# Clearing two mask rows per head pair from a small block of zeros instead of from zero rows of the same stack

## What was changed

The destination stays: partitions 3, 35, 67 and 99 of the query stack, 8 pairs by 512 values each. The source was another four partitions of the same stack (7, 39, 71 and 103), which hold zeros; it becomes the first four partitions of the tile `ZERO` (512 bf16 zeros per partition, read as 256 fp32), repeated 16 times. The destination is written as 16 stretches of 256 values per partition.

```diff
         def u_zr(en, e, beta, par, k, banks, prev):
             if en == "sp":
                 after(e, "f_st", beta, 19)
-                e.dma_start(QS[par][MROW:P:32, :, :], QS[par][MROW + 4:P:32, :, :]).then_inc(s_zero, 16)
+                e.dma_start(QS[par][MROW:P:32, :, :].rearrange("p a (i s) -> p (a i) s", i=2),
+                            ZERO[0:4, :].bitcast(FP32).rearrange("p (o s) -> p o s", o=1).to_broadcast([4, 2 * PAIRS, 256]))\
+                 .then_inc(s_zero, 16)
```

## The program it belongs to

```python
x  = L0_attn_x                                  # (16, 512, 256)
xn = _layernorm(x, axis=-1)
# attention: q, k, v = xn Wq^T, xn Wk^T, xn Wv^T, 16 heads of 16
scores = jnp.einsum('bhsd,bhtd->bhst', q, k)
scores = jnp.where(mask, -jnp.inf, scores)      # causal
attn = jax.nn.softmax(scores / sqrt(D), axis=-1)
out = jnp.einsum('bhst,bhtd->bhsd', attn, v)
s = jnp.einsum('bse,fe->bsf', out, Wo)
# ffn: weights are integers / 127
h = jax.nn.silu(gate) * up
g = _silu(jnp.einsum('bsh,dh->bsd', h, wd))
return x + s * g
```

## Where the time went without the edit

| | |
|---|---|
| median of 3 runs | 947.55 us (945.36 to 948.08) |
| the profiled execution | 947.55 us, its span 945.8 us |
| PE busy | 914.8 us, 97% of the span |
| DVE busy | 707.2 us, 75% |
| ACT busy | 585.8 us, 62% |
| POOL busy | 495.1 us, 52% |
| share of PE in the chain that ended last | 91% |
| DMA queue q1 | 84400 packets, 132.47 MB, 41.8% of 16 engines |
| the zero copy (L481) | 16 issues of 64 KB, 0.57 us each on SP's queue |
| start-up fill of a whole stack's bias rows from the zeros (L653) | 512 KB, 8.7 us from issue to landing |

### One profiled run, no edit

How to read it: one execution, slowest core, us unless ns; L and a number is a source line. 1 busy time by engine, 2 the same in 40 slices (tenths; PEclk the granted TensorE clock), 3 DMA queues, 4 the chain that set the end, 5 groups by cost and what they waited for, 6 DMA issues and landing times.

```text
span 945.8 us, 22760 instructions
## 1 busy us (share of the span) xinstructions
PE 914.8 (97%) x9065; PEld 685.6 (72%) x9065; DVE 707.2 (75%) x950; ACT 585.8 (62%) x796; POOL 495.1 (52%) x681
## 2 busy tenths in 40 slices
PE   3999999999999999999999999999999999999995
PEld 2777767776868777686877868777786867768654
DVE  5985868778696887868788786877778697776823
ACT  5356664757576675756657575665757557575771
POOL 4253553736456464645636455473745547364553
PEclk9999999999999999999999999999999999999999
DMA  6704235353353534535343453534345253543323
GB/s 221 213 25 170 84 116 169 100 198 132 134 164 127 170 106 179 154 125 171 129 151 126 170 152 117 176 132 158 130 148 162 104 185 120 175 131 135 118 93 98
DMA packets 84507, 133.97 MB, mean 142 GB/s; under 512 B 13680, under 2 KB 34928, under 8 KB 84336
## 3 DMA queue, kind: packets, MB, share of 16 engines
q1 hardware_dynamic: 84400, 132.47, 41.8%
HBM read 53.22 MB, written 25.75 MB: 83 GB/s over the span
## 4 chain that ended last, share of the span: by engine, by line
PE 91%; DVE 2%; DMA 2%; POOL 2%; issue 1%; ACT 1%; SPq 0%; POOLq 0%; ACTq 0%; DVEq 0%
PE bank L194 48%; PE values L525 15%; PE bank L434 12%; PE bank L492 11%; PE bank L447 4%; DMA o_reciprocals<-scratch_r 1%; ACT probs L500 1%; DVE row_max L457 1%; PE bank L463 1%; POOL o_compact L566 1%; PE bank L668 0%; DMA scratch_r<-sum_reciprocals 0%; DVE x_in L259 0%; DVE xt_lo L279 0%; DMA sums<-scratch_o 0%
## 5 line engine op out<-in xcount | busy, mean ns | idle before, releaser
L457 DVE TENSOR_REDUCE row_max<-bank 128x2 f32<-128x768 f32 (+3 forms) x352 | 384.9, 1124 | 63.5 <-PE bank L447 60.3
L500 ACT ACTIVATE probs<-bank 128x1024 f32<-128x1024 f32 x320 | 320.4, 1026 | 122.2 <-PE bank L492 120.8
L507 POOL TENSOR_SCALAR_AFFINE_SELECT probs<-probs 128x256 f32<-128x256 f32 (+1 forms) x448 | 194.0, 450 | 275.1 <-ACT probs L500 274.1
L525 PE MATMUL values<-probs,v 128*17 128x512 f32 (+3 forms) x2048 | 166.2, 436 | 0.9 <-POOL probs L507 0.9
L393 POOL TENSOR_TENSOR h_lo<-gated,h_hi 128x512 fp32r<-128x512 f32 x96 | 124.6, 1298 | 74.8 <-ACT h_hi L390 72.7
L434 PE MATMUL bank<-k_stack,q_stack 64*128 64x128 f32 (+3 forms) x1024 | 155.3, 363 | 1.5 <-DVE row_max L457 1.2
L492 PE MATMUL bank<-q_stack,k_stack 64*128 64x512 f32 (+3 forms) x1024 | 142.2, 350 | 1.3 <-DVE row_max L457 0.7
L434 PEld LDWEIGHTS bank<-k_stack,q_stack 64*128 64x128 f32 x1024 | 83.1, 186 | 66.9 <-issue 30.4
L492 PEld LDWEIGHTS bank<-q_stack,k_stack 64*128 64x128 f32 x1024 | 82.9, 186 | 39.1 <-issue 17.3
L366 DVE SCALAR_TENSOR_TENSOR gated<-gated,bank 128x512 f32<-128x512 f32 x96 | 65.8, 685 | 55.4 <-ACT gated L363 55.4
L194 PE MATMUL bank<-xt_hi,wg_hi 128*128 128x256 f32 x384 | 99.3, 293 | 1.6 <-DVE gated L379 1.6
(11 more groups left out here) (123 smaller groups left out, 1624.4 us busy)
## 6 DMA issues: line engine op xcount, KB each, us to landing
k_stack<-qk_hi SPq DMA_DIRECT2D x64, 256.0 KB, 2.5
q_stack<-qk_hi SPq DMA_DIRECT2D x64, 256.0 KB, 2.5
scratch_o<-o SPq DMA_DIRECT2D x64, 256.0 KB, 2.2
x_again<-x SPq DMA_DIRECT2D x16, 512.0 KB, 4.7
k_stack<-qk_lo SPq DMA_DIRECT2D x32, 256.0 KB, 2.5
q_stack<-qk_lo SPq DMA_DIRECT2D x32, 256.0 KB, 2.6
o_compact<-scratch_o SPq DMA_DIRECT2D x32, 256.0 KB
o_reciprocals<-scratch_r SPq DMA_DIRECT2D x32, 256.0 KB
```

What stands on the lines that cost most here:

```text
L457: signal(e.tensor_reduce(rows, scores, axis=AX.X, op=ALU.max), "d_sm")
L500: signal(e.activation(PR[:, (SCORES * beta + k) % SLOTS, :, :], both(banks), ACT.Exp, scale=SCALE_S), "d_ex")
L507: last = e.affine_select(out=diag, in_=diag, compare_op=ALU.is_ge, fill=0.0, base=0, pattern=[[0, many], [1, P]], channel_multiplier=-1)
L525: last = nc.tensor.matmul(PVB[32 * c:32 * c + VW, j * P:S], V[par][:, j, 4 * g + c, :], PR[:, (SCORES * beta + 5 * g + kind) % SLOTS, pari ...
```

## On the chip

The edit cost 0.72% of the run time.

| | before | after |
|---|---|---|
| median | 947.38 us (945.36 to 948.08, 6 runs) | 954.27 us (951.81 to 956.25, 6 runs) |
| ratio, 95% interval | | 1.0072 (1.0057 to 1.0087) |
| span of the profiled execution | 945.8 us | 954.3 us |
| PE share of the chain that ended last | 91% | 81% |
| POOL's wait for the reciprocals, 16 times | 28.6 us | 43.9 us |

The kernel became 0.7% slower, 6.9 us by the medians. The period comes from the copy's issues on SP's queue (273.52 to 831.27 us before, 272.64 to 837.20 after). Ten periods hold 6.8 us more. The profiled pair lies 8.5 us apart; 1.4 us of that are after the last copy, where the granted clock of the last 16 us was 0.71 (0.86 before) and the closing product took 3.93 us for 18 matmuls. The ten periods alone account for the 6.9 us of the medians, so I do not count this to the cause.

A forecast was written before the change was run, and what follows sets the result against it. The prediction took the matrix engine as the bound. 14 middle images give 0 and the tail gains 0.3 us: 947.55 - 0.3 is 947.2 us, range 945.0 to 949.0.

The forecast's parts named there:

- What bounds the kernel: Between 120 and 930 us the matrix engine bounds: PE busy 804.16 of 810 us, POOL 438.17, DMA share 0.42.
- the direction of the copy's own time: Zero copy, per image: four 16 KB rows may hold the reciprocal load back 0.7 to 1.2 us; 64 stretches spread better.
- 14 images give 0: Middle images: an earlier reciprocal load gains 0 us, as POOL idles nearly half and PE waits for nothing hanging on it.
- The strongest way to slower: Short stretches slower, reciprocals 2 us later, masks late, PE loses 0.3 us in 15 images: about 952 us; slower, chance 0.05.
- the copy acts through the transfer issued behind it: On the DMA queue, the change can move only the reciprocal load right behind the copy; POOL's multiply needs that load.
- The gain in the tail: Last reciprocal load, on the path in the tail: at most 0.67 us gained, 0.3 us counted.

## Afterwards

### Why the prediction was wrong

The forecast was 947.2 us and no change, within 945.0 to 949.0; 954.27 us were measured, a ratio of 1.0072 (1.0057 to 1.0087). The copy of zeros became twice as long, mainly because its source rows are neighbours now. It held back the load of the reciprocals behind it, and the matrix engine lost 0.7 us in each image.

**What bounds the kernel was right, but it hid the risk.** The prediction took the matrix engine as the bound, and it was: it idled 0.05 us of the 550 us between 280 and 830 us before the change. After it, it idled 4.99 us of the same stretch.

**The step that failed first: the direction of the copy's own time.** The prediction said that 64 short stretches "can spread that work better" than four long rows, so that the transfer behind them would come earlier. No row stood behind that. The copy went from 1.4 us (four packets of 1.23 us) to 2.9 us (64 packets of 0.15 us), and POOL's multiply started 6.0 us after the issue of the reciprocals instead of 4.8 (medians of 12 images). The short packets did not spread: as with the four long rows, at most four of them were in flight at once in 11 of 12 copies (five in the other). With long rows from neighbouring partitions the packets show the holding back directly: half of the reciprocals' rows moved only as the copy's packets ended.

**The main cause is where the zeros are read from: four neighbouring partitions (0 to 3) instead of four that lie 32 apart.** With the same 64 pieces read from partitions 3, 35, 67 and 99 the kernel took 946.61 us, ratio 0.9983 (0.997 to 0.9997) to the kernel before: the whole loss was gone. With the long rows of before read from partitions 4 to 7 it took 950.43 us, 1.0035 (1.0021 to 1.0048): the place alone costs. The four kernels make a square (the last row was timed against its own runs of the kernel before, 947.4 us):

| source rows | pieces | copy, us | issue of reciprocals to multiply, us | period, us | time, us |
|---|---|---|---|---|---|
| 32 apart | 4 of 16 KB (before) | 1.4 | 4.8 | 55.77 | 947.5 |
| 32 apart | 64 of 1 KB | 1.8 | 5.1 | 55.72 | 946.6 |
| neighbours | 4 of 16 KB | 2.5 | 5.5 | 56.01 | 950.4 |
| neighbours | 64 of 1 KB (the change) | 2.9 | 6.0 | 56.46 | 954.3 |

The copy's length adds up: 1.1 us for the place, 0.4 us for the cut. The time does not: the cut alone costs nothing, the place alone 2.9 us, both 6.8 us, since the first part of the delay falls into spare time. Measured from the same matmul of each image, the multiply starts 0.3, 0.9 and 1.3 us later than before in the three other kernels (medians of 11 images), and the mask that follows it on POOL had 1.03 us to spare before. The second route, over ACT and DVE, had less: with the long rows from neighbouring partitions ten images lost 2.3 us, 1.3 at the scores that wait for the bank and 0.5 at the value product.

The Trainium skill, "SBUF — State Buffer", section "Door 1: The DMA port swizzle", states that partitions 0 to 3 share one DMA port, and partitions 4 to 7 another, and gives 27.6 GB/s for a transfer that reaches only partitions 0 to 3. An estimate from that page is 64 KB / 27.6 GB/s = 2.4 us, and half of it for 3, 35, 67 and 99 or for 7, 39, 71 and 103, each of which it puts on two ports. The copies of 2.5 and 2.9 us against 1.4 and 1.8 agree in size. The 1.6 us of the copy issued behind the reciprocals does not fit it, and no run here tells one port from mere nearness.

The same skill, "DMA: Bandwidth & Descriptors", section "Why a DMA increments its semaphore by 16 and not by 1", says that a transfer is given to the largest number of DMA engines, up to 16, that divides the slowest dimension of both its sides, and on SyncE's queue to the lowest-numbered ones. That makes four for the copy, with its 4 partitions, and eight for the reciprocals, read as 8 heads into 128 partitions. The trace agrees: with the long rows from neighbouring partitions, the reciprocals moved 64 rows beside the copy and 64 after it, four at a time in either half.

**The step that failed second: "14 images give 0".** The prediction held that a delay of the reciprocals reaches nothing in the images of the middle, as POOL (GpSimd) is idle for nearly half of the time, 438.17 us busy of 810, and the matrix engine waits for nothing that hangs on it. But what counts is the one causal mask that POOL applies to the exponentials right behind the multiply. In the image near 440 us it ended 1.17 us ahead of the value product that needs it (1.03 us in the median). The multiply came 1.26 us later, which used that up, and the product, now 0.15 us behind the mask's end, started 0.25 us late. A bank freed late by way of ACT (ScalarE) and DVE (VectorE) cost 0.19 us more in that image. Over ten images the period grew from 55.77 to 56.46 us, 6.8 us in all. The strongest way to slower that the prediction named was this one (reciprocals late, masks late behind the multiply, PE losing 0.3 us per image, 952 us). It was held to be unlikely, and it is what happened: the multiply came 1.3 us later and not 2 us, and the loss per image was 0.7 and not 0.3 us.

**That the copy acts through the transfer issued behind it was right.** The prediction named this as what the change can move. In the changed kernel 6.6 of the 6.8 us that ten images lost stand at two matmul groups that wait for work behind the multiply: the value product, and the scores that need the late bank. With the copy's code unchanged, but issued behind the reciprocals, the kernel took 944.77 us, ratio 0.9977 (0.9968 to 0.9987). That run alone does not prove it, since the swap also issued the load 1.64 us earlier in the image, ahead of a wait, and the copy took 1.6 us there instead of 2.9.

**The gain in the tail did not come.** The prediction counted 0.3 us for a shorter hold of the last reciprocal load. That load held the chain for 4.13 us before and 4.26 us after; the zero copy there is issued behind it. No run took the copy away, so how long the long rows of before held the load back is not measured.

### What to carry to other kernels

A small DMA that nobody waits for still has a price: the transfer issued right behind it. Look up who waits for that one, and how much time its engine's next instruction has to spare; that number, here 1.03 us in the median, and not the engine's busy share, says when the matrix engine begins to idle. When a tiny block is used as a source for a DMA, take its rows from partitions as far apart as the destination's, and issue such a housekeeping copy, with the wait ahead of it, behind the load that is on the path.

### What the runs showed of the hardware that was not expected

- Reading four rows from neighbouring partitions took 2.5 us for 64 KB where rows 32 apart took 1.4 us, in packets of the same size and number (1.90 and 1.23 us each).
- Cutting four rows of 16 KB into 64 pieces of 1 KB repeated from one source added 0.4 us, in either place. Read from neighbouring rows, at most four pieces were in flight at once in 11 of 12 copies, as with the long rows.
- The same 64 pieces from neighbouring partitions took 1.6 us instead of 2.9 us when they were issued behind the reciprocals. That is left open.
- The copy's packets began 1.9 us after its issue, and two transfers of one queue overlapped: with the long rows from neighbouring partitions, half of the later one (64 of 128 rows) moved beside the earlier, half waited for its end.
